# First group's projections interleaved by chunk, with dummy matmuls ahead, in a post-norm decoder layer

### What does this kernel compute?

```python
qkv = jnp.einsum('bsd,od->bso', x, w_qkv) + b_qkv
q, k, v = jnp.split(qkv, 3, axis=-1)
...
scores = jnp.einsum('bqhd,bkhd->bhqk', q, k) * scale
scores = scores + alibi[None, :, None, :]
scores = jnp.where(causal[None, None, :, :], scores, jnp.float32(-1000000000.0))
attn = jax.nn.softmax(scores, axis=-1)
out = jnp.einsum('bhqk,bkhd->bqhd', attn, v).reshape(B, S, D)
...
x = _layernorm(x + _L0_attn_ref(x, ...), axis=-1)
x = _layernorm(x + _L0_xattn_ref(x, ctx_4096, ...), axis=-1)
x = _layernorm(x + _L0_ffn_ref(x, ...), axis=-1)
```

### What was edited?

The first unit's q, k and v are projected together, chunk by chunk, into three banks (the third is the one that later takes the value products). Its weights come in four pieces for each kind, of 1, 1, 2 and 4 chunks; each piece is split by ScalarE and GpSimd as it comes. The first four input chunks are loaded from ScalarE's queue. Three dummy matmuls on a zeroed tile (float32, 128 x 512) are put in front. Loads and splits of the second batch's inputs are spread over steps 1 to 3, one split in a head's portion of a step. In step 1, 24 products stand ahead of the first scores (12 before), and fewer behind them.

```diff
+WARM = 3
...
-    SPLITS = {0: ((), (), (8, 9), (10, 11, 12, 13)), 1: ((), (), (), (14, 15))}
+    SPLITS = {1: ((), (8,), (9,), (10,)), 2: ((11,), (12,), (13,), ()), 3: ((14,), (15,), (), ())}
+    LOADS_X = {1: (C, C + 1, C + 2, C + 3), 2: (C + 4, C + 5), 3: (C + 6, C + 7)}
+    FIRST_CHUNKS = ((0, 1), (1, 2), (2, 4), (4, 8))
+    BEFORE_SCORES = 24
+    AFTER_SCORES = {0: (0, 0, 0, 3), 1: (6, 3, 3, 3), 2: (6, 3, 3, 3), 3: (6, 3, 3, 3)}
...
-            load_w(0, Q)
-            for n in range(XR):
-                load_x(n)
-            load_w(0, K)
-            load_w(0, V)
+            for k, (first, end) in enumerate(FIRST_CHUNKS):
+                for kind in range(3):
+                    sp.dma_start(w_raw[:, kind, first:end, :].rearrange("p c n -> p (c n)"),
+                                 dram["wqkv"][kind, :, first * P:end * P]).then_inc(w_first_in[k], 16)
             for n in range(XR, C):
                 load_x(n)
...
             load_w(1, Q)
-            for n in range(C, C + XR):
-                load_x(n)
             load_w(1, K)
...
-            split_w(0, K)
-            split_w(0, V)
+            for n in range(3 * len(FIRST_CHUNKS)):
+                first, end = FIRST_CHUNKS[n // 3]
+                pool.wait_ge(w_first_hi, n + 1)
+                nc.gpsimd.tensor_tensor(w_half[LO][:, n % 3, first:end, :], w_raw[:, n % 3, first:end, :],
+                                        w_half[HI][:, n % 3, first:end, :].bitcast(fp32), ALU.subtract
+                                        ).then_inc(w_done if end == C else w_first_lo, 1)
...
+            for n in range(XR):
+                act.dma_start(x_raw[:, n, :], dram["x_t"][0, n, :, :]).then_inc(x_in[n], 16)
             act.wait_ge(zero_done, 1)
             nc.scalar.activation(zero[:, :], zero[:, :], ACT.Exp, bias=0.0, scale=0.0)
...
+            for k, (first, end) in enumerate(FIRST_CHUNKS):
+                for n in range(first, end):
+                    split_x(n)
+                    if n == first:
+                        act.wait_ge(w_first_in[k], 48)
+                        for kind in range(3):
+                            last = nc.scalar.activation(w_half[HI][:, kind, first:end, :], w_raw[:, kind, first:end, :], ACT.Copy)
+                            last.then_inc(w_first_hi, 1)
...
+                        source = o_ps if isinstance(s, int) and s == 1 else proj[1 - par]
+                        nc.scalar.activation(v_t[:, :], source[:, :], ACT.Identity,
...
-            dve.wait_ge(w_hi_done, 1)
-            nc.vector.tensor_tensor(w_half[LO][:, Q, :, :], w_raw[:, Q, :, :],
-                                    w_half[HI][:, Q, :, :].bitcast(fp32), ALU.subtract).then_inc(w_done, 1)
+            nc.vector.memset(att_t[:, :], 0.0).then_inc(warm_done, 1)
...
+            def project_first():
+                for c in range(C):
+                    pe.wait_ge(x_done, c + 1)
+                    for k, (first, end) in enumerate(FIRST_CHUNKS):
+                        if c == first and end < C:
+                            pe.wait_ge(w_first_lo, 3 * (k + 1))
+                    for kind, target in enumerate((proj[0], proj[1], o_ps)):
+                        if c == FIRST_CHUNKS[-1][0]:
+                            pe.wait_ge(w_done, kind + 1)
+                        for n, (a, b) in enumerate(PAIRS):
+                            last = nc.tensor.matmul(target[:, :], w_half[a][:, kind, c, :], x_half[b][:, 0, c, :],
+                                                    start=(c == 0 and n == 0), stop=(c == C - 1 and n == 2))
+                        if c == C - 1:
+                            last.then_inc(proj_done, 1)
...
+                    project_first()
+                    return
...
-                        project_next(12)
+                            project_next(BEFORE_SCORES)
...
+            pe.wait_ge(warm_done, 1)
+            for n in range(WARM):
+                nc.tensor.matmul(misc[:, :], att_t[:, 0:P], att_t[:, :], start=True, stop=True)
```

More of the change, by code:

```diff
@@ L127, in attention @@
     w_in = [sem(f"w_in{k}") for k in range(3)]
+    w_first_in = [sem(f"w_first_in{k}") for k in range(4)]
+    w_first_hi = sem("w_first_hi")
+    w_first_lo = sem("w_first_lo")
+    warm_done = sem("warm_done")
     w_hi_done = sem("w_hi_done")
@@ L223, in load_w @@
                 sp.dma_start(w_raw[:, kind, :, :].rearrange("p c n -> p (c n)"), source).then_inc(w_in[kind], 16)
-            load_w(0, Q)
-            for n in range(XR):
-                load_x(n)
-            load_w(0, K)
-            load_w(0, V)
+            for k, (first, end) in enumerate(FIRST_CHUNKS):
+                for kind in range(3):
+                    sp.dma_start(w_raw[:, kind, first:end, :].rearrange("p c n -> p (c n)"),
+                                 dram["wqkv"][kind, :, first * P:end * P]).then_inc(w_first_in[k], 16)
             for n in range(XR, C):
                 load_x(n)
+            sp.dma_start(qkv_bias[:, :], dram["qkv_bias"]).then_inc(consts_in, 16)
             sp.dma_start(consts[:, :], dram["consts"]).then_inc(consts_in, 16)
-            sp.dma_start(qkv_bias[:, :], dram["qkv_bias"]).then_inc(consts_in, 16)
             load_w(1, Q)
-            for n in range(C, C + XR):
-                load_x(n)
             load_w(1, K)
@@ L246, in step @@
                         load_x(B * C + (s - (UNITS - 2)) * C // 2 + n)
+                if isinstance(s, int) and s in LOADS_X:
+                    for n in LOADS_X[s]:
+                        load_x(n)
                 if works(s, 1):
                     load_w(s + 1, V)
-                if isinstance(s, int) and s == 0:
-                    load_x(C + XR)
-                    load_x(C + XR + 1)
                 if has(s, 0):
@@ L261, in step @@
                                          qk[rows, a:b + 1:b - a, :].bitcast(fp32)).then_inc(stacked[j], 16)
-                if isinstance(s, int) and s == 0:
-                    for n in range(C + XR + 2, B * C):
-                        load_x(n)
                 if works(s, 2):
@@ L284, in split_w @@
             def split_w(u, kind):
-                pool.wait_ge(w_hi_done, u * 3 + kind + 1)
+                pool.wait_ge(w_hi_done, (u - 1) * 3 + kind + 1)
                 nc.gpsimd.tensor_tensor(w_half[LO][:, kind, :, :], w_raw[:, kind, :, :],
@@ L337, in split_w @@
             def split_w(u, kind):
-                act.wait_ge(w_in[kind], u * 16 + 16)
+                act.wait_ge(w_in[kind], u * 16)
                 wait(act, proj_done, (u - 1) * 3 + kind + 1)
@@ L377, in step @@
                         settled(act)
-                        nc.scalar.activation(v_t[:, :], proj[1 - par][:, :], ACT.Identity,
+                        source = o_ps if isinstance(s, int) and s == 1 else proj[1 - par]
+                        nc.scalar.activation(v_t[:, :], source[:, :], ACT.Identity,
                                              bias=bias_of(s - 1, V)).then_inc(v_t_done, 1)
@@ L604, in project @@
                             wait(pe, (qk_done, v_t_done)[kind], (s * 2, s)[kind])
-                        if kind == Q and not (isinstance(s, int) and s == 0):
+                        if kind == Q:
                             pe.wait_ge(x_done, 3 * C if early is not False and early >= 0 else (batch + 1) * C)
-                    if isinstance(s, int) and s == 0 and kind == Q and pair == 0:
-                        pe.wait_ge(x_done, c + 1)
                     last = nc.tensor.matmul(proj[(par + kind) % 2][:, :], w_half[a][:, kind, c, :],
@@ L634, in step @@
             def step(s, par, batch):
+                if isinstance(s, int) and s == 0:
+                    project_first()
+                    return
                 done = 0
@@ L644, in project_next @@
                             done += count
-                    if isinstance(s, int) and s == 1 and j == 0:
-                        project_next(12)
+                    parts = (6, 3, 3, 6)
+                    if isinstance(s, int) and s == 1:
+                        parts = AFTER_SCORES[j]
+                        if j == 0:
+                            project_next(BEFORE_SCORES)
                     if scores:
@@ L652, in step @@
                         score_piece(h, j, 1 - par, 1)
-                    if not (isinstance(s, int) and s == 1 and j == 0):
-                        project_next(6)
+                    project_next(parts[0])
                     if j == 3 and has(s, -2):
@@ L665, in step @@
                         flip_piece(h - 1, (j - 1) % 2, 1)
-                    if not (isinstance(s, int) and s == 1 and j == 0):
-                        project_next(3)
+                    project_next(parts[1])
                     if j == 0 and has(s, -1):
@@ L676, in step @@
                         score_piece(h, j, 1 - par, 2)
-                    if not (isinstance(s, int) and s == 1 and j == 0):
-                        project_next(3)
+                    project_next(parts[2])
```

(2 more changed lines are left out.)

### Where does the old version spend its time?

One profiled execution on the slowest core, in us unless ns is written; L12 is line 12 of the kernel. 1 busy time (PEld: TensorE's weight loads), 2 busy tenths in 40 slices (PEclk: granted clock), 3 DMA queues, 4 the chain that ended last, 5 costly groups with the idle time before them and its releaser, 6 DMA issues. The chain is left out here.

```text
span 1533.4 us, 24319 instructions
## 1 busy us (share of the span) xinstructions
PE 1507.2 (98%) x8336; PEld 1104.0 (72%) x8336; DVE 670.0 (44%) x1435; ACT 663.8 (43%) x1367; POOL 350.6 (23%) x250
## 2 busy tenths in 40 slices
PE   7999999999999999999999999999999999999998
PEld 5788888888887788888788885544468854444786
DVE  5777777767774638722133564311210042121012
ACT  5677777777885333223235432311123322111332
POOL 4455455454662333444100000000000000000000
PEclk9999999999999999999999999999999999999999
DMA  8456465464763423233233331222222214222122
GB/s 265 132 144 167 107 159 147 127 176 107 179 187 132 157 83 96 83 124 95 76 97 89 90 90 56 83 68 82 70 67 76 89 55 142 77 80 85 50 74 96
DMA packets 67511, 167.12 MB, mean 109 GB/s; under 512 B 9968, under 2 KB 9968, under 8 KB 67440
## 3 DMA queue, kind: packets, MB, share of 16 engines
q1 hardware_dynamic: 67440, 166.18, 37.1%
HBM read 124.19 MB, written 8.39 MB: 86 GB/s over the span
## 5 line engine op out<-in xcount | busy, mean ns | idle before, releaser
L1688 PE MATMUL f_bank<-x2t_hi,gu 128*128 128x512 f16 x896 | 339.6, 379 | 1.1 <-PEq L1234 1.1
L1688 PE MATMUL f_bank<-x2t_lo,gu 128*128 128x512 f16 x896 | 339.6, 379 | 0.0
L610 PE MATMUL proj<-t_hi,w_hi 128*128 128x512 f32 x432 | 185.4, 429 | 8.1 <-DVE t_lo L485 8.1
L610 PE MATMUL proj<-t_lo,w_hi 128*128 128x512 f32 x432 | 171.2, 396 | 0.0
L610 PE MATMUL proj<-t_hi,w_lo 128*128 128x512 f32 x432 | 170.7, 395 | 0.0
L286 POOL TENSOR_TENSOR w_lo<-w_raw,w_hi 128x1024 fp32r<-128x1024 f32 x53 | 127.8, 2412 | 169.8 <-ACT w_hi L341 169.8
L1688 PEld LDWEIGHTS f_bank<-x2t_hi,gu 128*128 128x128 f16 x896 | 87.7, 98 | 106.8 <-issue 1.8
L1688 PEld LDWEIGHTS f_bank<-x2t_lo,gu 128*128 128x128 f16 x896 | 87.7, 98 | 105.1
L1731 PE MATMUL f_bank<-wd,h_hi 128*128 128x512 f32 x416 | 162.2, 390 | 0.0
L1731 PE MATMUL f_bank<-wd,h_lo 128*128 128x512 f32 x416 | 161.9, 389 | 0.0
L1598 DVE SCALAR_TENSOR_TENSOR gated<-f_bank,gated 128x512 f32<-128x512 f32 x56 | 38.7, 692 | 246.3 <-PE f_bank L1688 246.3
(11 more groups left out here) (150 smaller groups left out, 2534.8 us busy)
## 6 DMA issues: line engine op xcount, KB each, us to landing
stack<-qk SPq DMA_DIRECT2D x256, 128.0 KB, 2.4
gu<-in_gate_up SPq DMA_DIRECT2D x56, 512.0 KB, 3.5
w_raw<-in_wqkv SPq DMA_DIRECT2D x48, 512.0 KB, 4.8
dw_raw<-in_dense SPq DMA_DIRECT2D x42, 512.0 KB, 3.5
ctx_raw<-in_ctx SPq DMA_DIRECT2D x64, 256.0 KB, 2.7
wd_raw<-in_down SPq DMA_DIRECT2D x56, 256.0 KB, 2.6
x_raw<-in_x_t SPq DMA_DIRECT2D x16, 256.0 KB, 4.0
att_t_scratch<-att_t SPq DMA_DIRECT2D x16, 256.0 KB, 5.0
```

What stands on the lines that cost most here:

```text
L610: last = nc.tensor.matmul(proj[(par + kind) % 2][:, :], w_half[a][:, kind, c, :], x_half[b][:, batch, c, :], start=(n % (3 * C) == 0), sto ...
L1688: last = nc.tensor.matmul(bank[:, :], gu[:, p, g, c, :], x2t_half[half][:, b, c, :], start=(c == 0 and half == HI), stop=(c == C - 1 and h ...
```

### What were the times without the change?

| | before |
| --- | --- |
| median of three runs | 1536.17 us |
| the runs | 1536.12, 1536.17, 1537.32 us |
| span of the profiled execution | 1533.4 us |
| TensorE busy | 1507.2 us (98%) |
| VectorE busy | 670.0 us (44%) |
| ScalarE busy | 663.8 us (43%) |
| GpSimd busy | 350.6 us (23%) |
| TensorE busy, 0 to 20 us | 11.90 us |
| TensorE busy, 20 to 40 us | 18.13 us |
| TensorE busy, 40 to 60 us | 17.42 us |
| TensorE busy, 60 to 80 us | 20.00 us |

### Faster or slower?

The edit cost 1.4% of the run time.

The changed kernel took 1558.1 us (median of four runs, 1557.5 to 1559.9) against 1536.6 us for the kernel before (also four runs): a ratio of 1.0144, with a 95% interval of 1.0132 to 1.0156. It is 21.5 us slower.

What follows compares the result with a forecast made beforehand. TensorE (98% busy) bounds the kernel; only early idle time and cold start can be won. About 15 us before becomes 6.3 + 3.6 + 0.5 to 2 + 1.5 to 2.5, about 14 us: 1535.0 us, range 1530.5 to 1539.5 us.

Steps and rivals of the forecast that it cites:

- the 2.0 us wait should go: Behind the first scores: a TensorE wait of 2.0 us was to vanish, while some 1.5 us of waiting stays.
- Start and end of the first group: First q, k, v projections: first real matmul at about 6.3 us, 72 matmuls ending at about 23 instead of 27.5 us.
- The pause until the next weights are split: Behind the first projections: TensorE waits about 3.6 us for ScalarE and GpSimd to split the next group's q weights.
- The clock behind the pause: TensorE's matmuls early in the kernel: 0.5 to 2 us of low clock counted in the sum after the change.
- The score waits: TensorE around the first scores and softmax: 1.5 to 2.5 us of small waits counted in the sum after.
- about 14 us: TensorE's early idle time and low clock after the change, all terms summed, against about 15 us before.
- The fall of the clock: The 3.6 us pause or a gap behind the dummies slows 24 products by 0.2 us each, 4.8 us: about 1540 us.

### Why was the prediction wrong?

The forecast was 1535.0 us, a gain of 1 us; the measured time is 1558.1 us, 21.5 us slower. The change has two parts: the first unit's projections in a new order, with dummy matmuls ahead, and the loads and splits of the second batch's inputs (chunks 8 to 15), which are spread over steps 1 to 3.

**The main cause is the spread of the second batch's loads and splits, which the prediction entered only as a gain** ("the 2.0 us wait should go"). With the spread alone put into the kernel before, it took 1556.2 us, 20.0 us more. The step that failed is that the spread's cost was put at nothing, without a reason: no term of the sum asks when the load of a spread chunk lands, or what stands behind its split in each engine's order. Two kinds of wait make up 17.5 of the 21.5 us, and both were undone without removing any work:

- *The split of chunk 14 stood first in step 3, and its load was issued behind the 16 copies of q and k of the step before.* ScalarE stood for 9.5 us with v's copy behind the split, TensorE stood for 8.6 us behind that copy, and the clock was low when it went on. VectorE stood too, for 12.8 us, with the biasing of scores behind its half of the split. Loading two chunks one step earlier took the changed kernel to 1550.8 us; leaving the loads and moving two splits to later heads took it to 1550.7 us. So 7.3 us hang on the place of the wait, not on the load. Which of the two engines' orders would have been enough was not tested.
- *VectorE's half of each split stood at the start of a head's portion of a step.* It needs ScalarE's half, which comes after the exponentials of the head before, and the biasing of scores that were already there waited behind it: 2.6 to 3.2 us of VectorE's idle time for a split. With the same splits moved to the end of the portion, in addition to the earlier loads, the kernel took 1540.6 us, 10.2 us less.

VectorE was not short of time for this work (10.71 of 20 us busy from 80 to 100 us in the changed kernel). The notes in the Trainium skill state the rule behind both in "TensorE: Matmul & The Clock Gate", section "Architectural detail: the array is 16× 32×32, not 1× 128×128": ScalarE and VectorE work strictly first in, first out. This trace agrees: ScalarE stood for 9.5 us until 107.69 us with v's copy behind it, though the last product of that v had started at 95.63 us.

**The rest, about 4 to 6 us, is the first group, whose gain was forecast too large and whose costs too small.** With this part alone the kernel took 1542.4 us, 6.2 us more than before, where the forecast had a gain of about 1 us.

- Start and end of the first group: forecast 6.3 us and 23 us, measured 7.19 us and 24.6 us. So it ended 2.7 us earlier than before, not 4.5 us. GpSimd's first pieces set the start, and later ones made one further short wait (1.6 us with the first).
- The pause until the next weights are split: forecast 3.6 us, measured 3.48 us. Mechanism and size held.
- The clock behind the pause: the forecast had 0.5 to 2 us of low clock in all, and a fall behind the pause only as a way to a slower time, at 4.8 us. It fell, for eight matmuls at 0.43 instead of 0.23 us (1.6 us), and a second time from 46.4 us on. Filling the pause with dummy matmuls took the kernel with the first group alone from 1542.4 to 1539.0 us. So the low clock is worth about 3 us of the 6 us, an estimate with a wide margin (about 1 to 6 us by the intervals of the two runs).
- The score waits: forecast 1.5 to 2.5 us of small waits in all; with the first group alone, 3.4 us for VectorE at the scores are left, and 1.3 us for the exponentials. The 12 products moved ahead of the scores are missing behind them. That share was read from the trace and not tested by itself.

The forecast's own terms sum to 11.9 to 14.4 us of idle time and low clock, so "about 14 us" was near their upper end. What failed was not the adding but what the terms left out.

The two parts cost 20.0 and 6.2 us alone and 21.5 us together, so they overlap by 4.7 us, and nearly all of that is in step 1. At the start of the second unit's transposes of v, the spread alone is 3.5 us behind the kernel before (65.06 against 61.60 us), but on top of the new first group it is 1.0 us ahead (67.62 against 68.62 us). In the spread alone TensorE stands there for 4.71 us behind the late load of chunk 8, in the changed kernel for 1.85 us. That this is the whole reason was not tested.

The fall of the clock was named as the strongest way to a slower time, at 1540 us. It was real, but it was the smaller part, and the larger was not seen.

### What carries over to other kernels?

Moving a small piece of work to "where the engine has time" moves its wait, too: before placing it, ask which instructions stand behind it in that engine's order, and what it waits for at that moment. Put such work behind the latency-critical instructions of its portion, and issue its load before a long series of other transfers on the same queue. A part that only shortens the start is worth what is left when the next stage's inputs are no earlier: here 2.7 us of earlier projections became a pause of 3.5 us, and a slow clock on top.

### What did the runs show of the hardware?

The clock needs no long pause to fall. In the changed kernel the spacing of matmuls rose a second time at 46.4 us, and the longest wait since the low stretch before, which ended at 32.7 us, was 1.85 us; the timeline:

```profile
44.58 0.39 PE L648 MATMUL score<-stack 128*128 128x256 f32 x1 [1.85 <-DVE top L522]
...
46.38 0.63 PE L637 MATMUL proj<-t_lo,w_hi 128*128 128x512 f32 x1
46.81 0.63 PE L637 MATMUL proj<-t_hi,w_lo 128*128 128x512 f32 x1
```

On top of that wait came about 1.4 us of slower matmuls until 49.5 us, an estimate from the spacings there (a projection product 0.43 instead of 0.23 us, a group of three scores 0.99 instead of 0.55 us). That the waits set off the fall is read from their order and was not tested. "TensorE: Matmul & The Clock Gate" in the Trainium skill, section "What's actually happening", names two levels, 1.2 and 2.4 GHz; the spacings of 0.43 and 0.23 us, a ratio of 1.9, nearly agree with that.

VectorE's split of one chunk took 0.69 us in three of the five cases from 60 to 131 us in the kernel with two loads a step earlier, but 1.57 us at 75.03 us, while GpSimd made a bias tile from 75.01 us on. "SBUF — State Buffer" in the Trainium skill, section "SBUF: two separate sides", says that a GpSimd operation that reads SBUF and a VectorE operation with two SBUF inputs exclude each other for a whole instruction. This pair agrees with that, but it was not tested by itself.
